# A graph network's edge sort without its last low-bit merge, and the clearing of the sums moved to another queue

## What was changed

The sort's last two turns and the last merge of the low seven bits are left out, so that each tile holds the right 128 edges in no particular order. The smallest source of a pair is found by turning the first tile of each pair on TensorE and taking a minimum; a product with the identity and a multiplication by ones spread it to all partitions. Reductions over `rel` and `step` move into the sort, the y tiles are divided anew, and the clearing of the second layer's sums is issued by SyncE, ahead of its loads, instead of ScalarE.

```diff
-TURNS = 2 * BITS + 1
+TURNS = 2 * BITS - 1
+FIRSTS = PAIRS * Q
+FIRST_BLOCKS = -(-FIRSTS // P)
-Y_BEFORE = [26, 0, 6, 1, 6, 2, 6, 3, 6, 4, 6, 5, 6, 6, 6]
+Y_BEFORE = [31, 2, 7, 2, 7, 3, 7, 4, 7, 6, 7, 6, 7]
...
         @block.tensor
-            last_tiles = y_tiles_at(TURNS)
-            tables(last_tiles[:RING])
-            pe.wait_ge(unpacked, 2)
+            pe.wait_ge(staged, staged_before(TURNS)[0])
             pe.wait_ge(evacuated, evacuated_before(TURNS))
-            for c in range(4):
-                last = nc.tensor.matmul(ps_keys[:, c, 0:T // 4], ones_row[:], src_s[0:1, c * T // 4:(c + 1) * T // 4], start=True, stop=True)
+            for b in range(FIRST_BLOCKS):
+                n = min(P, FIRSTS - b * P)
+                last = nc.tensor.transpose(blocks[0:n, b, :], keys[SORTED][:, b * PAIRS * P:b * PAIRS * P + n * PAIRS:PAIRS], k.eye[:])
+            last.then_inc(firsts_turned, 1)
+            pe.wait_ge(lows, 5)
+            rows_at = apart_rows[:].rearrange("p b n -> p (b n)")
+            for a in range(0, FIRSTS, BANK):
+                b = min(FIRSTS, a + BANK)
+                last = nc.tensor.matmul(firsts_flat[:, a:b], ones_all[:], rows_at[:, a:b], start=True, stop=True)
             last.then_inc(spread_out, 1)
-            tables(last_tiles[RING:])
+            tables(y_tiles_at(TURNS))
...
         @block.vector
+                if x == 4:
+                    dve.wait_ge(keyed, 3)
+                    nc.vector.tensor_reduce(most[:], k.rel[:], AX.X, ALU.max).then_inc(extremes, 1)
+                if x == 6:
+                    nc.vector.tensor_reduce(least[:], k.rel[:], AX.X, ALU.min).then_inc(extremes, 1)
+                if x == 8:
+                    nc.vector.tensor_reduce(back[:], k.step[:], AX.X, ALU.min).then_inc(extremes, 1)
...
-            nc.vector.tensor_scalar(k.src_first[:].rearrange("p (a u) -> p u a", u=UNITS), by_unit(as_int(keys[1])[0:1, :])[:, :, :, 0],
-                                    -float(KEY_BASE), None, ALU.add).then_inc(unpacked, 1)
...
+            nc.vector.tensor_reduce(lowest[:, 0:whole], blocks[:, 0:whole, :], AX.X, ALU.min).then_inc(lows, 1)
+            nc.vector.tensor_reduce(lowest[0:rest, whole:whole + 1], blocks[0:rest, whole, :], AX.X, ALU.min).then_inc(lows, 1)
+            dve.wait_ge(lows, 2)
+            nc.vector.tensor_scalar(lowest_i[:], as_int(lowest), KEY_SHIFT, None, ALU.logical_shift_right).then_inc(lows, 1)
+            dve.wait_ge(lows, 3)
+            nc.vector.tensor_scalar(lowest_src[:], lowest_i[:], -float(KEY_BASE), None, ALU.add).then_inc(lows, 1)
+            dve.wait_ge(lows, 4)
+            nc.vector.tensor_tensor(apart_rows[:], k.eye[:].unsqueeze(1).broadcast_to((P, FIRST_BLOCKS, P)), spread(lowest_src[:], P, P), ALU.mult).then_inc(lows, 1)
...
+            dve.wait_ge(spread_out, 1)
+            nc.vector.tensor_copy(k.src_first[:].rearrange("p (a u) -> p u a", u=UNITS), firsts_flat[0:1, :].rearrange("p (u a) -> p u a", u=UNITS)).then_inc(unpacked, 1)
+            dve.wait_ge(unpacked, 2)
+            nc.vector.tensor_tensor(by_pair(k.src_rel[:]), by_pair(src_s[:]),
+                                    firsts_flat.rearrange("p (u a) -> p u a", u=UNITS).unsqueeze(3).broadcast_to((P, UNITS, P // PAIRS, PAIRS)),
+                                    ALU.subtract).then_inc(extremes, 1)
...
         @block.sync
         def _(sp):
+            zeroing = zero_tables(sp, k, k.sums1, SW, zero_out)
             either(k, sp, sync_steps)
+            sp.wait_ge(zero_out, 16 * zeroing)
...
         @block.scalar
         def _(act):
-            zeroing = zero_tables(act, k, k.sums1, SW, zero_out)
             either(k, act, scalar_steps)
-            act.wait_ge(zero_out, 16 * zeroing)
```

More of the change, by code:

```diff
@@ L172 @@
 Y_TILES = N // P
-Y_BEFORE = [26, 0, 6, 1, 6, 2, 6, 3, 6, 4, 6, 5, 6, 6, 6]
+Y_BEFORE = [31, 2, 7, 2, 7, 3, 7, 4, 7, 6, 7, 6, 7]
 def evacuated_before(x):
-    return sum(4 if y % 2 == 0 and y < TURNS - 1 else 2 for y in range(x))
+    return sum(4 if y % 2 == 0 else 2 for y in range(x))
 def y_tiles_at(x):
@@ L208, in phase_tables @@
         most, least, most_src, back, fits = (sb(f"t_{n}", [P, 1], FP32) for n in ("most", "least", "most_src", "back", "fits"))
-        bound_i = sb("t_bound_i", [1, PAIRS * Q], I32)
-        beyond = sb("t_beyond", [1, PAIRS * Q], FP32)
+        bound_i = sb("t_bound_i", [1, FIRSTS], I32)
+        beyond = sb("t_beyond", [1, FIRSTS], FP32)
+        lowest = sb("t_lowest", [P, FIRST_BLOCKS], FP32)
+        lowest_i = sb("t_lowest_i", [P, FIRST_BLOCKS], I32)
+        lowest_src = sb("t_lowest_src", [P, FIRST_BLOCKS], FP32)
+        apart_rows = sb("t_apart_rows", [P, FIRST_BLOCKS, P], FP32)
         least_beyond = sb("t_least_beyond", [1, 1], FP32)
-        ones_col, ones_row = sb("t_ones_col", [P, 1], FP32), sb("t_ones_row", [1, P], FP32)
+        ones_col, ones_all = sb("t_ones_col", [P, 1], FP32), sb("t_ones_all", [P, P], FP32)
         iota_i = sb("t_iota_i", [P, SPAN], I32)
@@ L223, in phase_tables @@
         cast, keyed, ones, made, numbered = sem("t_cast"), sem("t_keyed"), sem("t_ones"), sem("t_made"), sem("t_numbered")
-        extremes, unpacked, spread_out, fit, counted, flagged, covers = (
-            sem(f"t_{n}") for n in ("extremes", "unpacked", "spread_out", "fit", "counted", "flagged", "covers"))
+        extremes, unpacked, spread_out, fit, counted, flagged, covers, firsts_turned, lows = (
+            sem(f"t_{n}") for n in ("extremes", "unpacked", "spread_out", "fit", "counted", "flagged", "covers", "firsts_turned", "lows"))
         blocks = ps_keys[:].rearrange("p b n -> p (b n)").rearrange("p (u n) -> p u n", n=P)
         as_int = lambda x: x[:].bitcast(I32)
+        SORTED = staged_before(TURNS)[1]
+        firsts_flat = ps_keys[:].rearrange("p b n -> p (b n)")[:, 2 * BANK:2 * BANK + FIRSTS]
         mean = sb("w_mean", [P, G], FP32)
@@ L323, in _ @@
                     to, of = keys[0][:, first * P:after * P].rearrange("p (u n) -> p u n", n=P), blocks[:, first:after, :]
-                    if merge == 2 * BITS:
-                        nc.scalar.copy(to, of).then_inc(evacuated, 1)
-                    elif x % 2:
+                    if x % 2:
                         nc.scalar.activation(to, of, ACT.Copy, scale=sign[:, merge - BITS:merge - BITS + 1]).then_inc(evacuated, 1)
@@ L335, in _ @@
         def _(dve):
-            dve.wait_ge(numbered, 5)
+            dve.wait_ge(numbered, 6)
             for b in range(BITS):
@@ L361, in _ @@
                     nc.vector.tensor_copy(base_f[:], base_i[:]).then_inc(cast, 1)
+                if x == 4:
[5 more added lines that the diff above has]
+                    nc.vector.tensor_reduce(back[:], k.step[:], AX.X, ALU.min).then_inc(extremes, 1)
+                    dve.wait_ge(extremes, 3)
+                    nc.vector.tensor_scalar(most[:], most[:], float(WIDTH - 1), None, ALU.is_le).then_inc(fit, 1)
+                if x == 10:
+                    dve.wait_ge(fit, 1)
+                    nc.vector.scalar_tensor_tensor(out=most[:], in0=least[:], scalar=0.0, in1=most[:], op0=ALU.is_ge, op1=ALU.mult).then_inc(fit, 1)
+                    dve.wait_ge(fit, 2)
+                    nc.vector.scalar_tensor_tensor(out=most[:], in0=back[:], scalar=0.0, in1=most[:], op0=ALU.is_ge, op1=ALU.mult).then_inc(fit, 1)
                 first, after, part = DVE_PART
@@ L364, in _ @@
                 to, of = keys[0][:, first * P:after * P].rearrange("p (u n) -> p u n", n=P), blocks[:, first:after, :]
-                if merge == 2 * BITS:
-                    nc.vector.tensor_copy(to, of).then_inc(staged, 1)
-                elif x % 2:
+                if x % 2:
                     nc.vector.tensor_scalar(to, of, sign[:, merge - BITS:merge - BITS + 1], None, ALU.mult).then_inc(staged, 1)
@@ L378, in _ @@
                         side = 1 - side
-                elif x < TURNS - 1:
+                else:
                     for bit in range(merge - BITS, -1, -1):
@@ L384, in _ @@
             dve.wait_ge(staged, count)
-            nc.vector.tensor_scalar(as_int(keys[1]), as_int(keys[0]), KEY_SHIFT, None, ALU.logical_shift_right).then_inc(unpacked, 1)
+            ordered, plain = keys[SORTED], keys[1 - SORTED]
+            nc.vector.tensor_scalar(as_int(plain), as_int(ordered), KEY_SHIFT, None, ALU.logical_shift_right).then_inc(unpacked, 1)
             dve.wait_ge(unpacked, 1)
@@ L388, in _ @@
             by_pair = lambda x: x.rearrange("p (a u h) -> p u a h", u=UNITS, h=PAIRS)
-            nc.vector.tensor_scalar(by_pair(src_s[:]), by_unit(as_int(keys[1])), -float(KEY_BASE), None, ALU.add).then_inc(unpacked, 1)
-            nc.vector.tensor_scalar(k.src_first[:].rearrange("p (a u) -> p u a", u=UNITS), by_unit(as_int(keys[1])[0:1, :])[:, :, :, 0],
-                                    -float(KEY_BASE), None, ALU.add).then_inc(unpacked, 1)
```

(26 more changed lines are left out.)

## The computation

```python
def _L0_gnn_ref(x, edge_index, edge_type, weight, bias):
    x_transformed = jnp.einsum('ni,rio->rno', x, weight)      # 8 maps of every node
    row, col = edge_index                                      # src, dst
    messages = x_transformed[edge_type, col]
    return jax.ops.segment_sum(messages, row, num_segments=x.shape[0]) + bias

def _L1_gnn_ref(x, edge_index, edge_attr, W1a, ...):
    row, col = edge_index
    se = jnp.concatenate([x[row], edge_attr], axis=1)
    h = relu(group_norm(se @ W1a + b1a, ...))
    h = relu(group_norm(h @ W1b + b1b, ...))
    agg = segment_sum(h, col) / maximum(count(col), 1)
    g = relu(group_norm(concatenate([x, agg], 1) @ W2a + b2a, ...))
    return g @ W2b + b2b

x = _layernorm(x + _L0_gnn_ref(x, stack([src, dst]), edge_type_8, ...))
x = _layernorm(x + _L1_gnn_ref(x, stack([src, dst]), edge_attr_128, ...))
```

## Baseline

| what | value |
|---|---|
| median of 3 runs | 4848.6 us (4844.33 to 4861.3) |
| the profiled execution | 4846.15 us, span 4844.4 us |
| PE busy | 4256.2 us (88%) |
| DVE busy | 3651.7 us (75%) |
| POOL busy | 3364.4 us (69%) |
| ACT busy | 2735.8 us (56%) |
| 330 to 340 us | DMA share 0.95, 379 GB/s |
| 340 to 350 us | DMA share 1.01, 389 GB/s |
| granted clock of TensorE, 250 to 300 us | 0.91 |
| granted clock of TensorE, 330 to 350 us | 0.50 |
| queue of the zeroing (q10) | 1008 packets, 6.54 MB |

### Its profile

How to read it: one execution, slowest core, us unless ns; L and a number is a source line. 1 busy time by engine, 2 the same in 40 slices (tenths; PEclk the granted TensorE clock), 3 DMA queues, 4 the chain that set the end, 5 groups by cost and what they waited for, 6 DMA issues and landing times. The chain is left out here.

```text
span 4844.4 us, 101283 instructions
## 1 busy us (share of the span) xinstructions
PE 4256.2 (88%) x26221; PEld 3484.1 (72%) x26221; DVE 3651.7 (75%) x5781; ACT 2735.8 (56%) x5198; POOL 3364.4 (69%) x3523
## 2 busy tenths in 40 slices
PE   6767788888888888888859999999999999999977
PEld 3336666666666666666648998999999999999966
DVE  8864455555555555555559999999999999999979
ACT  3332222222222222222248898889988899888955
POOL 3727777777777777777747777777777777777700
PEclk8879999999999999999979999999999999999999
DMA  5457777777777777777758888888888888788844
GB/s 209 171 208 256 242 259 261 261 261 262 264 256 262 265 261 263 262 261 262 259 190 243 245 244 242 246 245 246 243 244 245 244 246 244 242 247 244 245 155 150
DMA packets 524671, 1169.11 MB, mean 241 GB/s; under 512 B 152433, under 2 KB 208754, under 8 KB 523826
## 3 DMA queue, kind: packets, MB, share of 16 engines
q1 hardware_dynamic: 388898, 833.50, 50.9%
q0 software_dynamic: 134688, 328.18, 24.1%
q10 hardware_dynamic: 1008, 6.54, 0.3%
HBM read 767.99 MB, written 399.82 MB: 241 GB/s over the span
## 5 line engine op out<-in xcount | busy, mean ns | idle before, releaser
L1040 POOL DMA_INDIRECT e_xa<-xa_table,e_xa_idx x1664 | 1631.6, 981 | 550.1 <-issue 474.3
L742 POOL DMA_INDIRECT e_vals<-y_table,e_y_idx x1664 | 1582.7, 951 | 525.3 <-issue 461.7
L840 PE MATMUL e_ps_span<-e_picks,e_vals 128*128 128x256 f32 x3328 | 839.2, 396 | 361.4 <-DMA e_vals<-y_table,e_y_idx 329.6
L619 ACT COPY e_edge_a<-e_ps_a 128x1024 f32<-128x1024 f32 x416 | 420.9, 1012 | 1253.4 <-PE e_ps_a L612 1249.0
L840 PEld LDWEIGHTS e_ps_span<-e_picks,e_vals 128*128 128x128 f32 x3328 | 608.9, 192 | 583.2 <-issue 374.5
L612 PE MATMUL e_ps_a<-w1a_e,e_ea 128*128 128x256 f32 x3328 | 792.8, 381 | 15.5 <-DMA e_ea<-in_ea_T 15.5
L612 PEld LDWEIGHTS e_ps_a<-w1a_e,e_ea 128*128 128x128 f32 x3328 | 623.4, 192 | 140.2 <-issue 43.9
L795 DVE TENSOR_TENSOR acc<-e_ps_span,acc 128x256 f32 x832 | 353.6, 425 | 450.9 <-PE e_ps_span L840 203.6
L1080 PE MATMUL e_psB<-w1b_c,e_hT 128*128 128x128 f32 x3328 | 686.4, 288 | 0.0
L1081 PE MATMUL e_psB<-w1b_c,e_hT 128*128 128x128 f32 x3328 | 643.9, 275 | 0.0
L1130 ACT ACTIVATE e_hT<-e_psT,gn1a 128x512 f32<-128x512 f32 x832 | 635.5, 764 | 3.5 <-PE e_psT L1055 3.5
(11 more groups left out here) (210 smaller groups left out, 5802.4 us busy)
## 6 DMA issues: line engine op xcount, KB each, us to landing
edge_a<-e_edge_a SPq DMA_DIRECT2D x416, 512.0 KB, 4.0
e_edge_a<-edge_a SPq DMA_DIRECT2D x416, 512.0 KB
e_ea<-in_ea_T SPq DMA_DIRECT2D x416, 256.0 KB, 3.2
hot<-e_hot SPq DMA_DIRECT2D x208, 360.0 KB
e_hot<-hot SPq DMA_DIRECT2D x208, 360.0 KB
y_table<-t_y SPq DMA_DIRECT2D x98, 512.0 KB, 2.8
e_vals<-y_table,e_y_idx POOLq DMA_INDIRECT x1664
e_xa<-xa_table,e_xa_idx POOLq DMA_INDIRECT x1664
```

Of the source, the lines that this page charges most:

```text
L742: nc.gpsimd.indirect_dma_start(vals[:, slot, j, :], None, k.y.rearrange("n (r c) -> (n r) c", r=R), bass.IndirectOffsetOnAxis(ap=y_idx[:, ...
L840: last = nc.tensor.matmul(ps_span[:, slot % RING, half * SPAN:(half + 1) * SPAN], vals[:, slot, j, :], picks[:, slot, j, :], start=j % PAI ...
L1040: nc.gpsimd.indirect_dma_start(xa[:, s, j, :], None, k.xa, bass.IndirectOffsetOnAxis(ap=xa_idx[:, s, j:j + 1], axis=0)).then_inc(gathered[ ...
```

## Expected

VectorE's sort was taken to set the pace up to the first layer, GpSimd's gathers to bound that layer. Terms: 21.9 + 4 - 2, about 24 us less, hence 4824 us; likely range 4814 to 4836 us.

## Measured

The kernel now needs 0.59% less time.

The changed kernel takes 4827.76 us (median of 5 runs, 4820.56 to 4830.44) against 4848.6 us; the ratio is 0.9941, with a 95% interval of 0.9922 to 0.9959.

A forecast was written before the change was run, and what follows sets the result against it.

The forecast's parts named there:

- The main cause: End of VectorE's sort, last merge's turn to first unpacking: cutting this 21.93 us stretch ends the sort about 21.9 us sooner.
- I allow 2 us back: Keys' turns on TensorE during the sort: larger y batches may make an early turn late at lower clock, costing 2 us.
- The tail: From the unpacking to the next phase's opening: rebuilt, with fewer y tiles behind, estimated at 22 us, 4 us less.
- The zeroing: Start of first layer: first gather some 7.5 us earlier, TensorE's first product some 11 us later; taken as cancelling.

## Looking back

### Why the prediction was nearly right

**The main cause.** The sort without its last merge ends some 22 us sooner, and with the y tiles moved ahead of it most of that reaches the next phase. With the merge alone put back into the changed kernel, the unpacking of the keys, VectorE's first step behind the sort, came 21.96 us later, the next phase opened 20.00 us later, and the kernel took 4846.11 us instead of 4824.05 to 4827.76. The prediction read 21.93 us from the stretch between the last merge's turn and the unpacking. That reading held because VectorE's compares and the turns between them were the chain that set the end of the sort. That the two numbers agree to 0.03 us is luck: four traces without the merge and with the new division have the unpacking anywhere from 278.12 to 279.47 us.

**The condition.** The y tiles had to be moved with it. With the old division of the y tiles in the changed kernel, the sort still ended early (280.21 us), but 21 tiles, copied every 1.72 us, stood behind it; the next phase opened at 331.80 us, later than the 329.84 us of before, and the kernel took 4857.58 us. The new division alone, in the kernel before, opened the phase 13.08 us sooner and took 4840.85 us, where the kernel before took 4851.64 beside it. So of the 31.86 us by which the changed kernel opens the phase sooner, 13.08 came with the division alone, and the other 18.78 with the cut on top of it. The prediction counted the tiles behind the sort (two instead of nine) but did not say that this count could take the whole gain.

**The step that failed: "I allow 2 us back" for the larger y batches.** The prediction feared that they would make an early turn of the keys late, with TensorE at its lower clock. Nothing was given back: the sort reached the point where the last merge used to begin at 278.98 us instead of 281.75, 2.77 us sooner. With the new division alone in the kernel before, it was there at 277.85 us, 3.90 us sooner, and the unpacking came 4.46 us sooner; VectorE's waits for turned keys fell from 27.4 to 21.2 us, and the granted clock between 50 and 250 us rose in its four stretches of 50 us (from 0.80, 0.86, 0.83 and 0.81 to 0.90, 0.93, 0.90 and 0.86). The first turn behind two y tiles instead of none shows how: in the changed kernel it took 1.64 us at a granted clock of 1.00, where it had taken 3.03 us at 0.50, and VectorE waited 1.30 us for it instead of 2.28. Ahead of it TensorE had stood idle for 1.21 us behind y tiles, where it had been 5.74 us. The Trainium skill, "TensorE: Matmul & The Clock Gate", section "Part 1: The HAM clock gate", says that the default state is the throttled one and activity releases it; these rows agree. Not every turn gains: the one at 156.13 us, with seven y tiles ahead of it, still took 3.04 us.

How much of the 2.77 us the division brings is open. With the old division put back into the changed kernel the sort ended only 1.23 us later, and like traces differ by 1.35 us. The reductions moved into the sort belong to the sum too, and no run moved them alone: with merge and new division, but the reductions inside, the same point came at 279.57 us, 1.72 us later than without them, where the prediction put them at nothing.

**The tail: 4 us expected, 7.16 us found.** From the unpacking to the opening of the next phase it shrank from 26.16 to 19.00 us. In both kernels y tiles set its end, not VectorE: the phase opened 5.67 us behind the end of the last y copy before, and 5.68 us behind it in the changed kernel, where VectorE had its last result, the flag that all distances fit, ready 2.23 us before the opening. With no tile behind the sort the phase opened some 0.3 us behind the flag: the old tail then took 17.54 us (the new division alone) and the new one 17.04 us (the merge put back). So the new minimum by turns, product and spreading costs no more than the old steps did beside the reductions that left; nearly all that the tail gained came from the tiles, and the two that stayed behind still cost some 2 us. This term had the right sign and was too small.

**The zeroing: taken to cancel, and it does.** Moving the clearing of the second layer's sums to SyncE let the first gather begin 1.94 us after the phase's opening instead of 10.46; but TensorE's first product, which needs the attribute load, came 21.19 us after the opening instead of 8.93. The prediction put this delay at some 11 us and named the zeros ahead of the load in the queue; it was 12.26 us, and most of it lay before the queue. SyncE first issued the zeroing, for 7.25 us, so the load was issued 8.95 us behind the opening instead of 0.89; then it landed 12.2 us after its issue instead of 8.0, behind 6.54 MB of zeros. The Trainium skill, "DMA: Bandwidth & Descriptors", section "Queues, rings and completion order", says that an engine consumes the descriptors of one ring in order and takes turns between queues. The smaller part of the delay agrees with that: on ScalarE's queue the load landed at 338.7 us, ahead of the last piece of the zeros (issued at 335.9 us, and no piece landed in under 4.0 us); on SyncE's it landed at 319.1 us, behind the zeros (the last piece issued at 303.8 us, none landing later than 14.2 us after its issue). The gathers then stalled for 10.01 us ahead of the thirteenth. The prediction said after four quads (of four gathers each); it was after three, since ScalarE, which writes the gathers' indices, wrote those of the fourth quad only behind its copy of the first product (at 323.90 us, the copy at 322.99). The thirteenth gather came 26.90 us after the opening, against 25.72 before. Timed side by side, the kernel took 4824.05 us with the zeroing on SyncE and 4825.7 us with it on ScalarE.

**The sum.** Predicted were 24 us less (4824 us). By the traces the next phase opened 31.86 us sooner; 30.68 us of that were left at the thirteenth gather, 27.50 at the last gather of the first layer, and 26.0 at the end. In the second trace of the changed kernel the last gather lay 30.99 us sooner, so the loss behind the thirteenth gather does not come with every execution. The ratio 0.9941 of the measured times is 29 us of 4848.6, and the two medians differ by 21 us. The time lies within the range. The two terms that missed were both set too low, by 7.9 us in all, which is less than what the runs of one kernel differ by (4820.56 to 4830.44 us); that the measured median came within 4 us of the forecast is in part luck.

### What to carry to other kernels

When two engines share a phase, cutting the one that ends last brings its full length only if the other's work is moved up into its gaps: the same 22 us were worth 20 us with the y tiles moved and nothing without, and the y tiles moved alone were worth 13. Two tiles left behind still cost 2 us, since the phase waited for the store of the last one. Where TensorE serves short requests on a critical chain, try its long work right ahead of them: here one such turn took 1.64 us at the higher clock instead of 3.03. And a bulk transfer put in front of a phase's first load delays that load by its issue on the same engine and by its bytes in the same queue (here 8.06 and 4.2 us); if the time saved elsewhere is about as long, the move is worth nothing.

### What the runs showed of the hardware that was not expected

The steady gathers of the first layer are not always equally fast, though their work is the same. In the changed kernel (columns: stretch, length, GpSimd's busy us with its instructions, TensorE's granted clock, DMA share, GB/s):

```profile
800.00:1200.00 400.00, 297.39 (x314) 0.98 0.78 257
1200.00:1600.00 400.00, 303.06 (x319) 1.00 0.80 263
```

Where the granted clock fell to 0.98 for a stretch, 314 gathers were issued instead of 319; five at 1.25 us each are about 6 us. The kernel with the new division alone shows the same (0.97 and 314), in another stretch of the same length 0.99 and 316. But the clock alone does not tell: between 400 and 800 us the kernel with the merge put back had 0.96 and 319 gathers, and the changed kernel in its second trace 0.98 and 320. The cause stays open. The loss is of the size of what the timings of one kernel differ by (4820.56 to 4830.44 us).
